# The entry of the last feed-forward stage of a GNN kernel: order of the normalisations, the last inverse root on VectorE, and the place of row sums, counts and transposes

## The chip, the cores and the metric

One NeuronCore of a Trainium2 chip runs the whole program in one launch. The metric is the device time of one execution in microseconds (us). Three executions of the kernel before took 1789.88, 1790.34 and 1791.08 us; the median, 1790.34 us, is the time to be beaten.

## The reference, cut to what matters

The program runs two layers on 3125 nodes with 256 features; each layer is a graph convolution and a feed-forward part (FFN). The change lies in the last FFN alone, which takes half of the rows, sends them through two matrix products, and leaves the others as they are:

```python
def _L1_ffn_ref(x, attention_mask, wr, br, w1, b1, w2, b2):      # x: normalised rows, (1, 3125, 256)
    weights = (jnp.einsum('bsd,do->bso', x, wr) + br)[..., 0]
    k = max(1, int(CAPACITY * s))                                # 1562
    kk = k - 1 if k > 1 else 1                                   # 1561 rows are taken
    _, idx = jax.lax.top_k(weights, k)
    sel_idx = idx[:, :kk]
    sel = jnp.take_along_axis(x, sel_idx[:, :, None], axis=1)
    h = jax.nn.gelu(jnp.einsum('bkd,dh->bkh', sel, w1) + b1)     # 256 -> 1024
    y = jnp.einsum('bkh,hd->bkd', h, w2) + b2                    # 1024 -> 256
    y = y * w_sel[..., None]
    processed = jnp.zeros_like(x).at[batch_idx, sel_idx].set(y)
    return processed + x
...
x = x + _L1_gnn_ref(_layernorm(x), edge_index, ...)              # _layernorm: (x - mean) / sqrt(var + 1e-5)
x = x + _L1_ffn_ref(_layernorm(x)[None], ...)[0]
```

So a taken row leaves as x + h + w * y (h its normalised row, w its router weight), any other as x + h.

## The kernel before, in words

The 3125 rows lie in SBUF as 25 tiles `X[:, t, :]` of 125 rows. Five tiles make a block; the last block is tiles 20 to 24 (`last`). The convolution ahead finishes the blocks in order. When four blocks are done, a search over the weights of these 20 tiles (`Choice`, run once in the convolution phase) picks 875 rows that are surely among the 1561, and GpSimd gathers the first 3 groups of 125 of them (`early_rows`, 260 values a row: 256 features, mean, inverse root, weight, one spare) by indirect DMA from `x_dram` (L2452). The last block then becomes ready, and `ffn_phase` (L2810) starts behind a barrier of all engines.

`ffn_phase` handles the taken rows in 13 tiles c in four groups, `GROUP`: group 0 is tiles 0 to 2 (gathered in the phase ahead), group 1 is tiles 3 to 6 (gathered at the start of this phase, L2897), group 2 is tiles 7 to 9 and group 3 is tiles 10 to 12, the last with 61 rows (both gathered once the second search has named the remaining 686 rows, L2904). Every engine has a queue in the order in which its code is written, and waits on semaphores:

- **SyncE (SP)** loads `b2` and `w2` (1024 KB, L2879), stores the last block of X to `x_dram` after `x_done` (L2882) and its mean, root and weight after `wt_done` (L2884), and stores the rows of the last two blocks to the output after `rest_done` (L2887).
- **GpSimd (POOL)** first clears the 30 semaphores of the phase ahead, one by one (`clear_past`, L2895), then issues the 4 gathers of group 1, waits for the second search (`ids_done`) and for the stores to `x_dram`, issues the 6 gathers of groups 2 and 3, and in the end scatters the 13 finished tiles to the output (L2909), after the stores of the rest.
- **VectorE (DVE)** prepares the last block (`full`: the activation of the convolution, L2946 and L2949; the sum into X, L2954; its mean and variance, L2957 and L2960), computes its weights (`row_weights`, L2110), and runs the second search: 8 rounds (`choice_round`, L2215) that fix 4 bits of the threshold each, then places of the rows (`choice_places`, L2249). `normalize(g)` (L2914) makes the normalised rows H of a group and then adds H to the gathered rows; `results(g)` (L2926) adds the bias, multiplies by the weight and adds the row; `rest_rows` (L2128) makes x + h for a whole block.
- **TensorE (PE)** runs, for each group, `transposes` (H to the layout that a product needs, into PSUM), `hidden` (8 blocks of 128 hidden units, 32 instructions, L3044) and `results` (8 units per tile, two instructions a unit, L3060). Between them stand the sums across partitions of the search: each round needs one small matmul (`choice_counts`, L2299), and the places need `choice_masks` (L2306, L2307) and `choice_ids` (L2315). The dictionaries in L3079 to L3081 say after which unit of a product each stands. TensorE's queue is in order, so a count that isn't ready holds up the product behind it.
- **ScalarE (ACT)** copies the transposed rows from PSUM to `HT` (`copies`), applies the GELU (L3008), and before the fifth block of group 0's `hidden` it computes the square root of the last block's variance (`last_root`, L2996).

The counts of the search write into PSUM bank 1 of `ps_t`, which the transposes use too; that is why `first_count` (L3070) also waits for group 1's copies.

## Time and profile before

The profiled execution itself took 1785.31 us; its span, from the first to the last instruction, is 1783.6 us.

| | us |
|---|---|
| median of three executions | 1790.34 |
| the profiled execution | 1785.31 |
| its span | 1783.6 |
| its last stage (`ffn_phase`), from the barrier at 1663.4 | 120.2 |
| TensorE busy, of the span | 1595.0 |
| VectorE busy, of the span | 1069.1 |
| ScalarE busy, of the span | 1093.6 |
| GpSimd busy, of the span | 81.4 |

A time in a row is counted from the span's start. "x3" at the end of a row says that three like instructions are merged in it, and the bracket behind gives the idle time of the engine ahead of it and what ended that. PEld is TensorE's weight load; SPq, POOLq and so on are the queues of those engines.

### The profile page before, as it was taken

Reading aid. Unit: us, or ns where it says so; the run is one execution under the profiler, and the core shown is the slowest. Engines: PE = TensorE matmul, PEld = TensorE weight load, DVE = VectorE, ACT = ScalarE, POOL = GpSimd, SP = SyncE. Lnnn points to the kernel's source line nnn. Section 1 sums busy time; section 2 is a strip of 40 time slices with the busy share of each in tenths; the row PEclk is TensorE's granted clock in tenths of the full one; section 3 lists DMA queues with packets and bytes.
Section 4 is the critical chain, followed back from the end, with each engine's and each line's share of the span. In section 5 each row is a group of like instructions: output and inputs, shape, how many; then the busy total and the mean of one; then the engine's idle time right before and its main releaser. Section 6 shows DMA issues by size and latency. Waiting matters only on the chain. (4 is left out here: it accounts for less than half of the span.)

```text
span 1783.6 us, 35614 instructions
## 1 busy us (share of the span) xinstructions
PE 1595.0 (89%) x11957; PEld 1403.6 (79%) x11957; DVE 1069.1 (60%) x1879; ACT 1093.6 (61%) x2002; POOL 81.4 (5%) x116
## 2 busy tenths in 40 slices
PE   5776777699999999998999799999999999997696
PEld 5666666599999999996666699987789998775455
DVE  5598889589999999996455311214241122677661
ACT  2387777688888888884334465565665555555221
POOL 3000000000000000002000100000000000021223
PEclk9888888699999999998999899999999999999798
DMA  7325555255030212203000244345554434564211
GB/s 205 90 70 158 158 175 150 81 157 122 16 97 22 71 40 60 52 1 87 1 0 0 58 124 122 106 123 135 131 138 123 123 105 123 140 178 125 62 46 37
DMA packets 134300, 170.03 MB, mean 95 GB/s; under 512 B 17104, under 2 KB 125829, under 8 KB 134178
## 3 DMA queue, kind: packets, MB, share of 16 engines
q1 hardware_dynamic: 124268, 155.61, 32.3%
q0 software_dynamic: 6368, 9.36, 2.1%
q10 hardware_dynamic: 3542, 3.46, 0.8%
q8 instruction: 73, 1.20, 0.3%
q14 instruction: 49, 0.40, 0.1%
HBM read 114.58 MB, written 53.76 MB: 94 GB/s over the span
## 5 line engine op out<-in xcount | busy, mean ns | idle before, releaser
L1611 PE MATMUL ps_sets<-arena,kinds_mem 125*125 125x195 bf16 (+1 forms) x2500 | 447.0, 247 | 24.8 <-DVE kinds_mem L1370 16.7
L1354 ACT ACTIVATE kinds_mem<-ed_rows,es_mask 125x625 bf16<-125x625 f32 x500 | 366.9, 810 | 59.2 <-PE ps_sets L1617 31.1
L1617 PE MATMUL ps_sets<-arena,kinds_mem 125*125 125x195 bf16 (+1 forms) x2300 | 396.7, 248 | 0.0
L1611 PEld LDWEIGHTS ps_sets<-arena,kinds_mem 125*125 125x125 bf16 x2500 | 342.4, 137 | 31.7 <-DVE kinds_mem L1370 23.6
L2779 ACT ACTIVATE onewide<-ring 125x625 fp32r (+1 forms) x350 | 239.7, 721 | 180.4 <-PE oneps L2508 106.7
L1617 PEld LDWEIGHTS ps_sets<-arena,kinds_mem 125*125 125x125 bf16 x2300 | 308.1, 134 | 0.0
L2480 PE MATMUL oneps<-onewide,parts_a 125*128 125x376 f32 (+1 forms) x2000 | 294.3, 309 | 9.0 <-DVEq L2567 7.6
L2480 PEld LDWEIGHTS oneps<-onewide,parts_a 125*128 125x128 f32 x2000 | 292.3, 190 | 10.1 <-DVEq L2565 7.9
L2508 PE MATMUL oneps<-oneparts_b,onewide 125*125 125x512 f32 x1125 | 263.7, 395 | 0.0
L2508 PEld LDWEIGHTS oneps<-oneparts_b,onewide 125*125 125x125 f32 x1125 | 207.6, 185 | 54.6 <-DVE onefull L2639 2.1
L1362 DVE TENSOR_TENSOR kinds_mem<-kinds_mem,blk 125x2500 bf16<-125x2500 bf16 x120 | 182.4, 1520 | 33.6 <-ACT kinds_mem L1354 28.5
L729 DVE TENSOR_TENSOR X<-iota_mem,cut_mem 128x2500 bf16<-128x2500 bf16 x125 | 178.2, 1459 | 14.7 <-issue 14.3
L1370 DVE TENSOR_TENSOR kinds_mem<-blk,kinds_mem 125x2500 bf16<-125x2500 bf16 (+1 forms) x110 | 167.5, 1523 | 8.2
L829 PE MATMUL ps_hist<-X 128*125 128x125 bf16 x1250 | 121.9, 255 | 45.7 <-DVE X L729 44.5
L829 PEld LDWEIGHTS ps_hist<-X 128*125 128x125 bf16 x1250 | 103.9, 165 | 59.3 <-DVE X L729 29.8
L2776 ACT ACTIVATE onewide<-ring 125x625 fp32r (+1 forms) x125 | 89.9, 720 | 72.2 <-PE oneps L2480 61.8
L2616 DVE COPY onemeansT<-oneps 128x375 f32<-128x375 f32 (+1 forms) x40 | 17.5, 479 | 189.8 <-PE oneps L2480 189.8
L774 ACT ACTIVATE kinds_mem<-ps_tr 125x500 f32 (+3 forms) x175 | 92.1, 568 | 0.7 <-PE ps_tr L839 0.6
L764 ACT ACTIVATE blk<-ps_hist 125x375 f32 (+3 forms) x150 | 60.4, 471 | 35.5 <-PE ps_hist L829 25.8
L2648 DVE TENSOR_SCALAR onefull<-oneps_w,oneinv 125x256 f32<-125x256 f32 x50 | 22.4, 480 | 82.8 <-PE oneps_w L2540 79.8
L839 PE MATMUL ps_tr<-ident_bf,blk 125*125 125x125 bf16 x375 | 53.0, 268 | 19.3 <-ACT kinds_mem L774 19.2
L2035 PE MATMUL ps_fm<-hT_moe,moe_w 128*128 128x313 f32 (+1 forms) x240 | 67.1, 432 | 2.7 <-ACT moe_a L1953 2.7
(452 smaller groups left out, 1837.6 us busy)
## 6 DMA issues: line engine op xcount, KB each, us to landing
ring<-counts SPq DMA_DIRECT2D x50, 683.6 KB
ring<-countsT SPq DMA_DIRECT2D x45, 683.6 KB
countsT<-kinds_mem SPq DMA_DIRECT2D x25, 683.6 KB
blk<-counts SPq DMA_DIRECT2D x20, 546.9 KB
counts<-blk SPq DMA_DIRECT2D x3, 3418.0 KB
counts<-kinds_mem SPq DMA_DIRECT2D x2, 3418.0 KB
ed_rows<-ed_dram SPq DMA_DIRECT2D x16, 273.4 KB
ring<-counts SPq DMA_DIRECT2D x50, 79.3 KB
```

Source lines behind the costliest of these rows:

```text
L729: v.tensor_tensor(out=hot[:, u, :, :, :, :].rearrange("q g e r c -> q (g e) r c"), in0=k.iota_rep[:, :, :, :], in1=k.cutG[:, bass.ds(i * U ...
L774: a.activation(tr[:, bass.ds(i % 2, 1), r * TQ * P:(r * TQ + n) * P].rearrange("p a c -> p (a c)"), ps_tr[0:P, r % 2, 0:n * P], ACT.Copy). ...
L829: last = t_.matmul(ps[0:P, PAIR[u], b, s * P:(s + 1) * P], col_hot[:, u, gg, :, c], row_hot[:, u, gg, :, c], start=(c == 0), stop=(c == 1))
L1354: return k.nc.scalar.activation(kinds_of(k)[:, slot, 0, :], k.ed_b[:, h, :], ACT.Relu, scale=MASK_SCALE, bias=k.es_mask[:, t, h:h + 1])
L1362: return k.nc.vector.tensor_tensor(out=kinds[:, lo:hi, 0, :], in0=kinds[:, lo:hi, 0, :], in1=k.blk[:, t0:t0 + n, :], op=ALU.min)
L1370: return k.nc.vector.tensor_tensor(out=kinds[:, lo:hi, 1, :], in0=k.blk[:, t0:t0 + n, :], in1=kinds[:, lo:hi, 0, :], op=ALU.subtract)
L1611: t_.matmul(out[0], kind[0], z[0], start=(t == 0), stop=False)
L1617: last = t_.matmul(out[1], kind[1], z[1], start=False, stop=(t == T - 1))
L2480: last = t_.matmul(ps[:, bank, 0:c1 - c0], rows[:, t % T, part * F + f * 128:part * F + (f + 1) * 128], wide[:, t % RF, c0:c1], start=(t = ...
L2508: last = t_.matmul(ps[0:P, kk, :], tile, rows[:, t % T, 0:2 * F], start=(t == 0), stop=(t == TB - 1))
L2776: a.activation(wide[:, t % RF, :], tile, ACT.Copy, accum_out=row_sums[:, bass.ds(i, 1), s, w:w + 1].rearrange("p a c -> p (a c)")).then_in ...
L2779: a.activation(wide[:, t % RF, :], tile, ACT.Copy).then_inc(wide_done, 1)
```

## The change

The diff does eight things, all in `ffn_phase`:

1. GpSimd issues group 1's gathers first and clears the semaphores behind them.
2. `normalize` makes H alone; the sums of H into the gathered rows become `add_rows`, which is called later.
3. `normalize(0)` is the first thing that VectorE does in the phase; before, it stood behind the work on `full`.
4. The copy of the last block's mean and variance to `k.MV` goes; `x_done` follows the variance.
5. The square root leaves ScalarE, with its semaphore. VectorE computes the inverse root itself in `last_weights`: an integer first guess and three Newton steps of three instructions, each with a drain. The weight is written to `stat` and to `wcol` by two instructions side by side.
6. `add_rows(0)` and `add_rows(1)` stand on either side of `results(0)`, `normalize(2)` stands ahead of the first `rest_rows`, and `add_rows(2)` and `add_rows(3)` follow `normalize(3)`.
7. The counts stand later in group 0's `results` (after units 5, 11, 17, 23 instead of 1, 7, 13, 19, 23) and otherwise in group 1's `hidden`; the masks follow its last block and the ids stand after unit 11 of `results(1)` instead of unit 7.
8. `transposes(3)` stands between `hidden(2)` and `results(2)` instead of behind `results(2)`.

```diff
--- before.py
+++ after.py
@@ -2839,7 +2839,9 @@
         w2 = sb("f_w2", [128, HB8, F], FP32)
         b2 = sb("f_b2", [P, F], FP32)
         A = sb("f_a", [128, HB8, QB], FP32)
-        std = sb("f_std", [P, T], FP32)
+        half = sb("f_half", [P, U], FP32)
+        root_i = sb("f_root_i", [P, U], I32)
+        square = sb("f_square", [P, U], FP32)
         st = sb("f_bn_st", [P, U, 6], FP32)
         mv = sb("f_bn_mv", [P, U, 2], FP32)
         warm = sb("f_warm", [P, 1], FP32)
@@ -2856,7 +2858,7 @@
         ps_o = pb("f_ps_o", [128, 2, 2, 512], FP32)
         spare = ps_t[0:P, 1, :]
         s.put_sums(spare[:, 0:NR * NQ], spare[:, NR * NQ:NR * NQ + 4 * T], spare[:, NR * NQ + 4 * T:NR * NQ + 4 * T + 2 * (NT - NTS)])
-        std_done, x_done, wt_done = sem("f_std_done"), sem("f_x_done"), sem("f_wt_done")
+        x_done, wt_done = sem("f_x_done"), sem("f_wt_done")
         x_stored, w_in, b_in = sem("f_x_stored"), sem("f_w_in"), sem("f_b_in")
         rows_in = [k.early_in, *(sem(f"f_rows_in{g}") for g in range(1, NGR))]
         rest_done, rest_stored = sem("f_rest_done"), sem("f_rest_stored")
@@ -2892,10 +2894,10 @@
             @block.gpsimd
             def _(pool):
                 g_ = nc.gpsimd
-                clear_past(k, pool)
                 for c in range(GROUP[1][0], NTS):
                     g_.indirect_dma_start(out=rows(c), out_offset=None, in_=k.x_dram[0:SURE_T * P, :],
                                           in_offset=bass.IndirectOffsetOnAxis(ap=row_ids(c), axis=0)).then_inc(rows_in[1], 16)
+                clear_past(k, pool)
                 pool.wait_ge(s.ids_done, 1)
                 pool.wait_ge(x_stored, 48)
                 for g in range(EARLY_GROUPS, NGR):
@@ -2918,10 +2920,41 @@
                         x = rows(c)
                         v.tensor_scalar(H[0:ROWS[c], c, :], x[:, 0:F], x[:, F:F + 1], x[:, F + 1:F + 2], ALU.subtract, ALU.mult).then_inc(h_ready, 1)
                     v.drain()
+
+                def add_rows(g):
+                    t0, n = GROUP[g]
                     for c in range(t0, t0 + n):
                         x = rows(c)
                         v.tensor_tensor(out=x[:, 0:F], in0=x[:, 0:F], in1=H[0:ROWS[c], c, :], op=ALU.add)
                     v.drain()
+
+                def last_weights():
+                    mean, root = k.stat[:, last, 0], k.stat[:, last, 1]
+                    v.tensor_scalar(half[:, :], mv[:, :, 1], EPS, None, ALU.add)
+                    v.tensor_copy(mean, mv[:, :, 0])
+                    v.drain()
+                    v.tensor_scalar(root_i[:, :], half[:, :].bitcast(I32), 1, None, ALU.logical_shift_right)
+                    for u in range(U):
+                        t = L * U + u
+                        v.scalar_tensor_tensor(out=junk[:, u, :], in0=X[:, t, :], scalar=k.stat[:, t, 0:1], in1=k.wr_b[:, :],
+                                               op0=ALU.subtract, op1=ALU.mult, accum_out=k.dot[:, t:t + 1])
+                    v.drain()
+                    v.tensor_scalar(root_i[:, :], root_i[:, :], -1.0, float(0x5f3759df), ALU.mult, ALU.add)
+                    v.drain()
+                    v.tensor_copy(root, root_i[:, :].bitcast(FP32))
+                    v.drain()
+                    for _ in range(3):
+                        v.scalar_tensor_tensor(out=square[:, :], in0=root, scalar=-0.5, in1=root, op0=ALU.mult, op1=ALU.mult)
+                        v.drain()
+                        v.tensor_tensor(out=square[:, :], in0=square[:, :], in1=half[:, :], op=ALU.mult)
+                        v.drain()
+                        v.scalar_tensor_tensor(out=root, in0=square[:, :], scalar=1.5, in1=root, op0=ALU.add, op1=ALU.mult)
+                        v.drain()
+                    v.tensor_tensor(out=k.dot[:, last], in0=k.dot[:, last], in1=root, op=ALU.mult)
+                    v.drain()
+                    v.tensor_scalar(k.stat[:, last, 2], k.dot[:, last], k.br_b[:, 0:1], None, ALU.add)
+                    v.tensor_scalar(s.wcol[:, last], k.dot[:, last], k.br_b[:, 0:1], None, ALU.add)
+                    v.drain().then_inc(wt_done, 1)
 
                 def results(g):
                     t0, n = GROUP[g]
@@ -2939,6 +2972,7 @@
                                                    op0=ALU.mult, op1=ALU.add)
                         v.drain().then_inc(y_done, len(tiles))
 
+                normalize(0)
                 choice_start(v, s)
 
                 v.tensor_scalar(keep[:, :], k.early_pos[:, :], SURE - 0.5, None, ALU.is_gt)
@@ -2949,8 +2983,6 @@
                 v.scalar_tensor_tensor(out=full, in0=full, scalar=0.0, in1=tmp[:, :, :], op0=ALU.max, op1=ALU.add)
                 v.drain()
                 v.tensor_tensor(out=s.wcol[:, 0:SURE_T], in0=keep[:, :], in1=lowest[:, :], op=ALU.add)
-                normalize(0)
-
                 v.tensor_tensor(out=X[:, last, :], in0=X[:, last, :], in1=full, op=ALU.add)
                 v.drain()
                 for u in range(U):
@@ -2959,23 +2991,24 @@
                 for u in range(U):
                     v.bn_aggr(out=mv[:, u, :], in_=st[:, u, :])
                 v.drain()
-                v.tensor_copy(k.MV[:, last, :], mv[:, :, :])
-                v.drain().then_inc(x_done, 1)
+                v.nop().then_inc(x_done, 1)
                 normalize(1)
-                row_weights(dve, std_done, 1, v, k, std, L, junk)
-                v.tensor_copy(s.wcol[:, last], k.stat[:, last, 2])
-                v.drain().then_inc(wt_done, 1)
+                last_weights()
                 for r in range(NR):
                     choice_round(dve, v, k, s, r)
                 choice_places(dve, v, k, s, pos, ids)
 
                 dve.wait_ge(b_in, 16)
+                add_rows(0)
                 results(0)
+                add_rows(1)
+                normalize(2)
                 rest_rows(v, k, L - 1, rest[:, 0:U, :])
-                normalize(2)
                 rest_rows(v, k, L, rest[:, U:2 * U, :])
                 v.nop().then_inc(rest_done, 1)
                 normalize(3)
+                add_rows(2)
+                add_rows(3)
                 for g in range(1, NGR):
                     results(g)
 
@@ -2993,17 +3026,10 @@
                                                 ps_t[:, b, i * KF * P:(i + 1) * KF * P].rearrange("p (q c) -> p q c", c=P)[:, :, 0:m], ACT.Copy)
                         done.then_inc(ht_ready, 1)
 
-                def last_root():
-                    act.wait_ge(x_done, 1)
-                    a.activation(std[:, last], k.MV[:, last, 1], ACT.Sqrt, bias=k.eps[:, 0:1])
-                    a.drain().then_inc(std_done, 1)
-
                 def hidden(g):
                     n = cols(g)
                     for o in range(HB8):
                         m = HB8 * g + o
-                        if g == 0 and o == 4:
-                            last_root()
                         act.wait_ge(f_done, m + 1)
                         a.activation(A[:, o, 0:n], ps_f[:, m % 2, 0:n], ACT.Gelu_apprx_tanh, bias=b1[:, o:o + 1]).then_inc(f_out, 1)
 
@@ -3076,12 +3102,14 @@
                 hidden(0)
                 transposes(1)
                 pe.wait_ge(w_in, 16)
-                results(0, {1: first_count, 7: count(1), 13: count(2), 19: count(3), 23: count(4)})
-                hidden(1, {1: count(5), 3: count(6), 4: count(7), 6: lambda: choice_masks(pe, t_, k, s)})
-                results(1, {HB8 - 1: lambda: choice_ids(pe, t_, s)})
+                results(0, {5: first_count, 11: count(1), 17: count(2), 23: count(3)})
+                hidden(1, {0: count(4), 2: count(5), 4: count(6), 6: count(7), 7: lambda: choice_masks(pe, t_, k, s)})
+                results(1, {HB8 + 3: lambda: choice_ids(pe, t_, s)})
+                transposes(EARLY_GROUPS)
                 for g in range(EARLY_GROUPS, NGR):
-                    transposes(g)
                     hidden(g)
+                    if g + 1 < NGR:
+                        transposes(g + 1)
                     results(g)
 
 
```

## Rows read from the trace of the kernel before

**Rows 1.** Chain of waits, its products: start, us, engine, tile, line, count.

```profile
1682.79 0.85 PE f_ps_t L3031 x8
1699.26 3.46 PE f_ps_f L3044 x8
1708.78 1.78 PE f_ps_f L3044 x4
1711.32 3.72 PE f_ps_o L3060 x16
1715.04 1.45 PE f_ps_t L2315 x25
1716.49 10.46 PE f_ps_o L3060 x48
1728.39 10.36 PE f_ps_f L3044 x32
1739.40 10.62 PE f_ps_o L3060 x48
1751.36 8.67 PE f_ps_f L3044 x32
```

**Rows 2.** Timeline of the entry: start, us, engine, line, operation, idle before.

```profile
1663.52 0.11 DVE L2210 MEMSET f_run<- 125x64 f32 x1 [4.16 <-PEq L2376]
1663.71 0.88 DVE L2946 TENSOR_SCALAR f_rest<-cut_mem,x_slope 125x1280 f32<-125x1280 f32 x1
1666.50 1.16 DVE L2919 TENSOR_SCALAR f_h<-ring 125x256 f32<-125x256 f32 x3
1666.95 1.51 PE L3031 MATMUL f_ps_t<-ident,f_h 125*128 125x125 f32 x6 [13.45 <-DVE f_h L2919]
1668.92 1.49 DVE L2954 TENSOR_TENSOR X<-X,cut_mem 125x1280 f32<-125x1280 f32 x1
1669.06 9.22 PE L3044 MATMUL f_ps_f<-f_hT,ffn_w 128*128 128x375 f32 x24 [0.59 <-ACT f_hT L2992]
```

**Rows 3.** Timeline of TensorE behind ScalarE's root.

```profile
1680.00 2.79 PE L3044 MATMUL f_ps_f<-f_hT,ffn_w 128*128 128x375 f32 x8 [1.72 <-ACT f_a L3008]
```

**Rows 4.** Windows: stretch, its length, busy PE, PEld, DVE, ACT, POOL, granted clock, DMA.

```profile
1669.06:1671.90 2.84, 2.84 (x5) 1.69 (x6) 2.77 (x6) 0.00 (x0) 2.23 (x3) 0.50 0.60 171
1671.90:1675.80 3.90, 3.90 (x14) 2.39 (x13) 0.94 (x7) 1.72 (x3) 1.08 (x1) 1.00 0.61 146
```

**Rows 5.** Timeline of the gathers; last row: DMA issues, us to landing.

```profile
1658.37 1.21 POOL L2452 DMA_INDIRECT ring<-x_dram,early_ids  x1 [0.30 <-issue]
1666.36 1.20 POOL L2897 DMA_INDIRECT ring<-x_dram,early_ids  x1 [6.79 <-issue]
1671.78 1.21 POOL L2897 DMA_INDIRECT ring<-x_dram,early_ids  x1 [0.30 <-issue]
1676.82 1.38 DVE L2919 TENSOR_SCALAR f_h<-ring 125x256 f32<-125x256 f32 x4 [3.84 <-DMA ring<-x_dram,early_ids]
f_w<-in_L_ffn_w_dram SPq DMA_DIRECT2D x1, 1024.0 KB, 8.7
```

**Rows 6.** Timeline of the weights on VectorE, up to the first search round.

```profile
1680.05 0.48 DVE L2117 SCALAR_TENSOR_TENSOR f_rest<-X,x_stat,router_w 125x256 f32<-125x256 f32 x1
1682.35 0.17 DVE L2122 TENSOR_TENSOR x_dot<-x_dot,x_stat 125x5 f32<-125x5 f32 x1
1683.19 0.55 DVE L2222 TENSOR_TENSOR f_ge<-f_wcol,step 125x375 bf16<-125x375 f32 x1
```

**Rows 7.** Timeline of the search rounds: threshold read (DVE) and count (PE).

```profile
1684.79 0.17 DVE L2229 TENSOR_SCALAR_CACHE_REDUCE f_ind<-f_ps_t 125x15 f32<-125x15 f32 x1 [0.43 <-PE f_ps_t L2299]
1687.67 0.22 PE L2299 MATMUL f_ps_t<-f_cnt_b,ones_b 125*125 125x15 bf16 x1 [0.23 <-DVEq L2227]
1693.33 0.17 DVE L2229 TENSOR_SCALAR_CACHE_REDUCE f_ind<-f_ps_t 125x15 f32<-125x15 f32 x1 [0.55 <-PE f_ps_t L2299]
1695.56 0.22 PE L2299 MATMUL f_ps_t<-f_cnt_b,ones_b 125*125 125x15 bf16 x1 [0.44 <-DVEq L2227]
```

**Rows 8.** Timeline behind the ids: group 2's normalisation, and the last scatters.

```profile
1724.97 1.18 DVE L2919 TENSOR_SCALAR f_h<-f_rows_in 125x256 f32<-125x256 f32 x3 [0.62 <-DMA f_rows_in<-x_dram,f_ids]
1769.91 1.18 POOL L2909 DMA_INDIRECT out_dram<-f_rows_in,f_ids  x1 [17.06 <-DVEq L2940]
```

## The prediction

> **What bounds the kernel now.** The page comes first: TensorE is busy for 89% of the span, and the change lies wholly in its last 120 us. What is read from there on is that stage: the chain of waits, then the timeline and the windows. The chain is a row of TensorE's products, one behind the other: `hidden` (`f_ps_f`), `results` (`f_ps_o`), `hidden`, `results` [rows 1]. So time is won in four places only: where TensorE starts late, where it stands still in group 0, where it waits for the search, and at the joints between groups.
>
> TensorE's first work is the transposes at 1666.95, behind the normalisation at 1666.50, and VectorE had been at work since 1663.52 on other things [rows 2]. The second place is the wait of 1.72 us for ScalarE, ended at 1680.00 [rows 3]. Third comes VectorE's own line: group 1's rows (1676.82), the weights, the first comparison of the search (1683.19), then eight rounds [rows 5 to 7]. Whoever is later at a count, TensorE or VectorE, sets it.
>
> All sums are made in the profiled execution: 1785.31 us, 1.7 us of it around the span of 1783.6. The median of the runs is 5.0 us above it; I take the difference that the sum gives off that median, since the two executions share their code.
>
> **TensorE's side.** The three normalisations of group 0 move from 1666.50 to 1663.52: 2.98 us earlier [rows 2]. Their rows must be there by then. The last of their gathers was issued at 1658.37; a gather of this phase took 1676.82 - 1671.78 = 5.04 us from issue to use, which gives 1663.41 [rows 5]. So they are just there. Transposes then start at 1663.97 and `hidden(0)` at 1669.06 - 2.98 = 1666.08.
>
> `hidden(0)` lasts 1682.79 - 1669.06 = 13.73 us before [rows 1, 2]. The same 32 instructions take 10.36 in group 2 [rows 1]. The clock was at 0.50 for the first 2.84 us, while TensorE ran behind a long idle time, and at 1.00 from 1671.90 [rows 4], which costs half of it, 1.42. So 13.73 - 10.36 - 1.42 = 1.95 us is ScalarE's root with its two table loads, and goes. I leave the cold start as long as it was: `hidden(0)` ends at 1666.08 + 11.78 = 1677.86, 4.93 us earlier. Group 1's transposes (0.85) and six units of `results(0)` at 10.62/24 = 0.44 us [rows 1] bring TensorE to the first count at 1677.86 + 0.85 + 2.66 = 1681.37.
>
> **VectorE's side.** GpSimd now clears its 30 semaphores after the gathers; nothing else waits for it until the ids. From the phase's first instruction to its first gather there were 1666.36 - 1663.52 = 2.84 us [rows 2, 5]; a little is the start of the gather itself, so I take 2.7. Moved as they are, the four gathers land at 1676.82 - 2.7 = 1674.1. Bounds: 1676.8, if they move by nothing, and 1671.5, since VectorE isn't free sooner. Before, it was idle for 3.84 us ahead of 1676.82 [rows 5], so from 1672.98; of its work up to there the sums of group 0, three instructions on the tiles that take the normalisation 1.16 [rows 2], and the copy to `MV`, a small one, 0.28 (below), move away.
>
> One thing speaks against this. L2946 handles 1280 elements in 0.88 us where L2954 takes 1.49 for as many [rows 2]: a faster mode. Before, it ran while GpSimd was clearing; now it stands among the gathers. Their issues spread over 1671.78 - 1666.36 = 5.42 us before [rows 5], beside other instructions, so that the rows can't tell what L2946 does to them. The Trainium skill (SBUF — State Buffer, "Who interferes with whom") says that VectorE in a mode that uses two ports blocks GpSimd from the shared port for the whole instruction, and with it the writing of a gather's descriptors. By that rule the gathers land up to 0.88 us later than I say, and without it as I say; that is rival (e).
>
> From landing on: four normalisations, 1.38 and a drain, 1.45 [rows 5]. The sums of group 1 are gone from here. `last_weights` isn't in the trace; I build it from the nearest rows. Small dependent instructions follow each other at (1683.19 - 1682.35)/3 = 0.28 us [rows 6]. Five row sums and one small instruction take 1682.35 - 1680.05 = 2.30. So: the variance plus EPS with the copy beside it 0.28; sums and shift 2.30; the integer guess and its copy 0.56; nine Newton instructions 2.52; the product 0.28; the two last side by side 0.36. That is 6.3 us. Bounds: 4.8 if the 14 steps of 0.28 cost only the 0.17 in which such an instruction is busy [rows 6]; 10.1 if each costs as much as one on 256 elements with a drain, some 0.55 [rows 6]. The work is on 125x5, as in the three rows whose step I took, so 6.3 stands.
>
> The first comparison is at 1674.1 + 1.45 + 6.3 = 1681.85. From it to the first threshold read it takes 1684.79 - 1683.19 = 1.60, and the count stands 0.26 ahead of the read [rows 6, 7]. So the first count runs at 1683.19. TensorE was there at 1681.37: it waits 1.8 us. VectorE is the later one, and more than a third of what TensorE wins ahead is given back here. The cold start and a late first instruction of TensorE are covered by this wait too.
>
> **The rounds.** From the first read the second count is ready after 1687.67 - 1684.79 = 2.88 us [rows 7], at 1686.33; TensorE, six units later, would be there at 1685.9. Then six units with a count, 2.74, are longer than a round, 1695.56 - 1693.33 = 2.23 from read to count and 0.26 to the next read [rows 7], so TensorE sets counts 2 and 3: 1689.05 and 1691.8. Count 4 stands one block of `hidden(1)` later (3.46/2 = 1.73 [rows 1]), at 1693.5, ready at 1691.8 + 0.26 + 2.23 = 1694.3: 0.8 us of wait. Counts 5, 6 and 7 follow at 3.47 each, 1704.7; VectorE is early for each. The last block ends at 1706.45, and `results(1)` starts 0.76 later, behind the last GELU (its 1710.56 to 1711.32 of before), at 1707.2 instead of 1711.32 [rows 1]: 4.1 us earlier.
>
> **The ids.** Masks stand one block later and ids four units later. Between them lay one block, 0.76 and 8 units (1.73 + 0.76 + 3.72 = 6.2 [rows 1]); now 0.76 and 12 units, 6.3. The one-hots are as ready as before. The ids end at 1707.2 + 5.5 + 1.45 = 1714.1 against 1716.49 [rows 1]. From there group 2's gathers take what they took, 1724.97 - 1716.49 = 8.48 [rows 1, 8], to 1722.6; TensorE has 20 units left, 8.7 us, until 1722.8. Normalising (1.18), the last transposes and the copy (together some 0.6) make `hidden(2)` start at 1724.4 instead of 1728.39: 4.0 us earlier. VectorE has `add_rows(0)`, `results(0)` and `add_rows(1)` in that gap: 13 instructions on 256 elements at 0.55 or less, 7.2 us, which the 8.48 cover.
>
> **Groups 2 and 3.** Between the end of `hidden(2)`, 1738.75, and the start of `hidden(3)`, 1751.36, lie 12.61 us, of which `results(2)` takes 10.62 [rows 1]. The transposes (0.86) now fill the wait for the last GELU (0.65) and the copies run beside `results(2)`: 12.61 - 10.62 - 0.9 = 1.1 us won. Group 3's normalisation stands behind group 2's (1.18) and both `rest_rows`, ten instructions on 256 elements at some 0.4 and two on 1280 at 1.49 [rows 2, 8]: 8.3 us, so it starts near 1731 and is done by 1732.2; `hidden(2)` ends at 1734.8. `rest_done` is hardly earlier than before, but GpSimd idles 17.06 us ahead of the last scatters [rows 8], which covers that. Behind `results(3)` nothing changes, bar one semaphore less to clear (0.1 at most).
>
> **Sum.** 4.0 + 1.1 = 5.1 us: 1790.34 - 5.1 = 1785.2 us.
>
> **Rivals.** (a) The gathers gain nothing: `w2`, 1024 KB, issued at the phase's start, is on its way for 8.7 us [rows 5] and shares the DMA engines with them, so that they land at 1676.8 as before. For it: their issues move from the end of that load towards its beginning. Against: before, too, the first and the last of them (1666.36, 1671.78) were issued while it ran. Every us that they are late is a us at the first count: 5.1 - 2.7 = 2.4 won, 1787.9.
>
> (b) Slower: the gathers move only once `w2` has landed, at 1663.5 + 8.7 = 1672.2. Then the last lands between 1672.2 + 5.42, their spread, and another 5.04 later: 1677.6 to 1682.7, say 1680.2. At 1679.2 the whole gain is gone; from there the change loses, 1.0 us at 1680.2: 1791.3. Against: in the two windows up to 1675.8, with gathers and other transfers under way, the DMA engines are busy for 0.60 and 0.61 [rows 4], not full.
>
> (c) The Newton steps cost their upper bound, 10.1 instead of 6.3: 1.3 won, 1789.0. Against: no small instruction in the rows takes that long.
>
> (d) The gathers land at the lower bound, as their issues go faster or fewer transfers stand in their way. Then TensorE is the later one at the first count, and the wait of 1.8 goes: 1783.4.
>
> (e) L2946 holds GpSimd for its 0.88 us: 4.2 won, 1786.1.
>
> **How the numbers follow.** Forecast 0.48, (a) 0.15, (b) 0.07, (c) 0.05, (d) 0.12, (e) 0.10, others 0.03. About 0.2% (3.6 us) is what a measurement of this kernel can tell from no change. The forecast, (d) and (e) are beyond it, at 0.70, of which the forecast's own edge takes 0.02; (a) and (c) are within, and half of (b). Faster 0.68, same 0.25, slower 0.07. The range reaches from (d), where TensorE's own line ends the gain, past (a): 1783.2 to 1788.4; it leaves out (b) and (c).
>
> **What would show it.** Right: transposes near 1664; no table load in `hidden(0)`; group 1's normalisation near 1674; the first count waiting for VectorE by some 2 us; `hidden(2)` near 1724.4; no gap between `results(2)` and `hidden(3)`. Wrong: a normalisation later than 1676, Newton instructions above 0.3 us, or a wait at the ids.

## The result, and the profile after

| kernel | median, us | lowest to highest, us | runs | ratio to before [95%] |
|---|---|---|---|---|
| before | 1787.56 | 1784.73 to 1791.08 | 9 | |
| after | 1781.41 | 1780.95 to 1784.91 | 9 | 0.9968 [0.9957, 0.9979] |
| before, the first three of its runs | 1790.34 | 1789.88 to 1791.08 | 3 | |

The change makes the kernel faster by 0.32%, or 5.7 us of 1787.56 [3.8 to 7.7]; the two medians themselves are 6.15 apart. Forecast were 5.1 us and 1785.2 us, in a range of 1783.2 to 1788.4. The gain came; the time lies below the range, as the level that I took the gain off was too high. So there are two questions: where the gain came from, and what makes the level.

The stage of the change, counted from ScalarE's table load at its start (1663.44 before, 1664.85 after) to the end of the span, takes 120.15 us before and 114.84 after: 5.31 us less. Its points, in us from that start:

| point | before | forecast | after |
|---|---|---|---|
| first transposes | 3.52 | 0.53 | 0.51 |
| first gather issued; last | 2.93; 8.34 | 0.2; 5.6 | 0.80; 5.66 |
| group 1's normalisation | 13.38 | 10.7 | 10.47 |
| first comparison | 19.75 | 18.41 | 17.94 |
| first count | 21.10 | 19.75 | 19.29 |
| `results(1)` | 47.88 | 43.8 | 43.83 |
| `hidden(2)` | 64.95 | 61.0 | 61.26 |
| `hidden(3)` | 87.92 | 82.8 | 82.73 |

The timeline of the kernel after, at the entry of the stage (start, us, engine, line, operation, idle before), answers [rows 2, 3, 5]:

```profile
1664.89 1.08 DVE L2921 TENSOR_SCALAR f_h<-ring 125x256 f32<-125x256 f32 x3 [4.32 <-PEq L2376]
1665.36 1.51 PE L3057 MATMUL f_ps_t<-ident,f_h 125*128 125x125 f32 x6 [10.64 <-DVE f_h L2921]
...
1665.64 1.19 POOL L2898 DMA_INDIRECT ring<-x_dram,early_ids  x1 [4.86 <-POOLq L2376]
...
1666.22 0.60 DVE L2979 TENSOR_SCALAR f_lowest<-early_pos 125x20 f32<-125x20 f32 x1
1666.30 1.18 DVE L2980 TENSOR_SCALAR f_rest<-cut_mem,x_slope 125x1280 f32<-125x1280 f32 x1
...
1667.46 13.13 PE L3070 MATMUL f_ps_f<-f_hT,ffn_w 128*128 128x375 f32 x32 [0.59 <-ACT f_hT L3025]
...
1670.51 1.37 POOL L2898 DMA_INDIRECT ring<-x_dram,early_ids  x1 [0.30 <-issue]
...
1675.32 1.38 DVE L2921 TENSOR_SCALAR f_h<-ring 125x256 f32<-125x256 f32 x4 [2.19 <-DMA ring<-x_dram,early_ids]
```

The normalisation is VectorE's first work now, and the transposes follow at once. `hidden(0)` is one row of 32 matmuls: the wait of [rows 3] is gone. The windows of the same stretch (length, busy PE, PEld, DVE, ACT, POOL, granted clock, DMA), to be held against [rows 4]:

```profile
1667.46:1673.00 5.54, 5.54 (x9) 3.19 (x10) 5.25 (x15) 0.71 (x2) 3.81 (x3) 0.50 0.88 234
1673.00:1680.43 7.43, 7.43 (x24) 4.32 (x23) 4.68 (x24) 3.31 (x6) 0.00 (x0) 0.99 0.38 112
```

The clock was at 0.50 for 5.54 us of `hidden(0)` instead of 2.84. It rose some 8.2 us into the stage, before 8.46: TensorE began 3 us earlier, and the rise stayed nearly where it was. Then the weights and the first count, in the timeline after [rows 6, 7]:

```profile
1679.88 0.17 DVE L2947 SCALAR_TENSOR_TENSOR f_square<-x_stat 125x5 f32<-125x5 f32 x1
...
1680.12 0.17 DVE L2949 TENSOR_TENSOR f_square<-f_square,f_half 125x5 f32<-125x5 f32 x1
...
1682.79 0.55 DVE L2222 TENSOR_TENSOR f_ge<-f_wcol,step 125x375 bf16<-125x375 f32 x1
...
1684.14 0.19 PE L2299 MATMUL f_ps_t<-f_cnt_b,ones_b 125*125 125x15 bf16 x1
...
1685.27 0.16 DVE L2237 TENSOR_TENSOR f_sel_f<-f_sel_f,f_found 125x1 f32<-125x1 f32 x1 [0.43 <-issue]
...
1687.60 0.22 PE L2299 MATMUL f_ps_t<-f_cnt_b,ones_b 125*125 125x15 bf16 x1 [0.58 <-DVEq L2227]
```

The row of the first count has no idle time before it: TensorE comes to it just as VectorE has it ready. The joints, in TensorE's timeline after [rows 1]:

```profile
1708.68 5.45 PE L3086 MATMUL f_ps_o<-f_w,f_a 128*125 128x256 f32 x24 [0.68 <-ACT f_a L3034]
...
1726.11 10.35 PE L3070 MATMUL f_ps_f<-f_hT,ffn_w 128*128 128x375 f32 x32 [0.63 <-ACT f_hT L3025]
1736.29 0.85 PE L3057 MATMUL f_ps_t<-ident,f_h 125*128 125x125 f32 x6
1737.12 10.62 PE L3086 MATMUL f_ps_o<-f_w,f_a 128*125 128x256 f32 x48
1747.58 8.55 PE L3070 MATMUL f_ps_f<-f_hT,ffn_w 128*128 128x311 f32 x32
```

From `hidden(2)` on nothing waits up to the end of `hidden(3)`.

### The profile page after: what moved, and what is told of

It reads as the page before. It is cut to its first block and busy times, and to the rows that moved or that the text cites. A ratio compares the mean times of both kernels' runs of the same rounds, so it can differ in the third digit from the quotient of the medians.

```text
span 1779.7 us, 35628 instructions
## 1 busy us (share of the span) xinstructions
PE 1597.2 (90%) x11957; PEld 1405.4 (79%) x11957; DVE 1070.2 (60%) x1890; ACT 1090.4 (61%) x1999; POOL 80.9 (5%) x116
## 3 DMA queue, kind: packets, MB, share of 16 engines
q10 hardware_dynamic: 3542, 3.46, 0.8%
## 5 line engine op out<-in xcount | busy, mean ns | idle before, releaser
L829 PE MATMUL ps_hist<-X 128*125 128x125 bf16 x1250 | 122.0, 256 | 43.8 <-DVE X L729 42.6
L2648 DVE TENSOR_SCALAR onefull<-oneps_w,oneinv 125x256 f32<-125x256 f32 x50 | 22.4, 480 | 82.8 <-PE oneps_w L2540 79.8
```

The costliest lines, as they stand in the source:

```text
L829: last = t_.matmul(ps[0:P, PAIR[u], b, s * P:(s + 1) * P], col_hot[:, u, gg, :, c], row_hot[:, u, gg, :, c], start=(c == 0), stop=(c == 1))
```

## The experiments

Theories of the gain. T: two lines, VectorE's (gathers, weights) and TensorE's (transposes, `hidden(0)`), meet at the first count, and whichever a change makes later sets the stage. Against it stand two rivals. One is that each part adds its own term; that is R in the expectations of `warm`, `sums_early`, `norm_late` and `rows_back`. The other is that TensorE alone sets the stage; that is U, and R in the expectations of `warm2` and `warm2_sums`. A single whole time can't judge them, as below; lengths of the last stage can, since the kernel before taken twice gave 120.15 and 120.29 us, the changed one 114.84 and 114.95.

**The same kernels again.** No edit.

> The kernel before once more, to see how much its time moves by itself. Theory A (the level): the executions of one kernel differ by several us ahead of the last stage, where the granted clock falls and rises in the first 360 us; then this kernel timed against itself gives a ratio within 0.1% of 1, its single times spread over some 6 us (1784 to 1791), the last stage, from its barrier to the end of the span, lasts 120.2 us within 1, and the stretch ahead of it (1663.4 us in the first profile) differs by 1 to 4 us. Rival B: the last stage itself varies (its cold start moves with the clock's phase), so that it lasts 118 to 123 us and the stretch ahead stays within 0.5 us of 1663.4.

> The changed kernel once more. Theory A: the last stage lasts 114.9 us within 1 again, that is 5.3 less than before, the gain against the kernel before is 5 to 6 us (0.30%, ratio 0.997), and the absolute time lies wherever the kernel before lies on this chip, less that. Rival B: part of the measured gain of 0.32% is chance in the level, and the ratio comes out nearer to 0.9985 or to 0.995.

The kernel before against itself: 1787.25 us (12 runs, 1783.31 to 1789.95) to 1786.83 (23 runs, 1782.45 to 1792.61), ratio 1.0004 [0.9992, 1.0015]. The changed one: 1783.98 (1778.43 to 1785.79), ratio 0.9981 [0.9968, 0.9995]. Equal kernels are 10 us apart from run to run, twice what is to be measured, and their last stages 0.15 us. The spread lies ahead of the stage: in executions with the same code up to there, the last stage starts between 1660.70 us (`counts_back`) and 1665.43 (`rows_back`).

The stage lengths are A's, but not all of A's numbers came. The second execution of the kernel before starts its last stage at 1663.26 us, 0.18 from the first and not 1 to 4; the single times spread over 10 us and not 6; and 0.9981 lies nearer to B's 0.9985 than to A's 0.997. So part of the 0.32% may be chance in the level, and the 5.3 us rest on the lengths of the stage.

**A single term of VectorE's line.** The row sums and the first operands of the root go ahead of the wait for the second gather:

```
-                normalize(1)
-                last_weights()
+                last_sums()
+                normalize(1)
+                last_weights()
```

> The variance plus EPS and the five row sums of last_weights stand ahead of normalize(1), where VectorE waits 2.2 us for the gathers. VectorE's first comparison then comes some 2.2 us earlier. Theory T: TensorE is still at the first count only at 1684.1 (cold start), so the stage is shorter by 0.0 to 0.3 us (114.7). Rival R: shorter by 2.0 to 2.3 us (112.8).

Its timeline at the first count:

```profile
1679.89 0.55 DVE L2222 TENSOR_TENSOR f_ge<-f_wcol,step 125x375 bf16<-125x375 f32 x1
...
1683.35 0.17 DVE L2229 TENSOR_SCALAR_CACHE_REDUCE f_ind<-f_ps_t 125x15 f32<-125x15 f32 x1 [2.28 <-PE f_ps_t L2299]
```

The comparison comes at 15.87 us of the stage instead of 17.94, and VectorE then stands for 2.28 us: the stage takes 114.67, 0.2 less, where adding terms (R) asked for 2.0 to 2.3. As T has it, what one line gains alone is given back at the meeting point.

**A single term of TensorE's line.** Unused products behind the last counts of the stage before, to have the clock up at `hidden(0)`:

```
+                    for _ in range(14):
+                        t_.matmul(ps_w[0:P, 0, 128:128 + F], k.ident[:, 0:P], W[:, 0, 0, :], start=True, stop=True)
```

> 14 extra products of TensorE on constants at the end of the phase ahead, results unused, so that the clock is up when the last stage begins. The cold start of hidden(0) (13.13 us against 10.36 warm) then goes, 2.8 us. Theory T (at the first count the later of TensorE's and VectorE's lines decides): VectorE's count is ready at 1684.04, TensorE was there at 1684.14, so TensorE now waits some 2.5 us there and the last stage is shorter by 0.1 to 0.3 us only (114.7). Rival R (each part adds its own term): the stage is shorter by 2.5 to 2.8 us (112.2).

It tells nothing of T and R: the granted clock was at 1.00 ahead of the stage, fell at 1667.0, after TensorE had stood for 2.0 us ahead of the transposes and while it stood for 0.75 more behind them, and `hidden(0)` was as slow as after. The stage took 115.1 us. The second form has seventeen such products, and more around the transposes:

```
+                keep_busy(1)
                 transposes(0)
+                keep_busy(2)
```

> The changed kernel with unused products added on TensorE: seventeen behind the last counts of the stage before, one ahead of and two behind the transposes of the first group, all into words that nothing reads (this is all they add; the outputs stay what they are). If the granted clock stays at 1.00 through hidden(0), its 64 matmuls take about 10.5 us instead of 13.1 and TensorE is at the first count 2.6 us earlier. Theory T (both engines reach the first count together in the changed kernel, 1684.04 VectorE, 1684.14 TensorE): the last stage stays at 114.7 to 115.0 us, since VectorE's comparison does not move. Theory R (TensorE alone sets the first count): 112.2 us. Theory C (a wait of 2.6 us ahead of the first count takes the clock to 0.50 again, as the wait of 4.15 us did where the table was cleared first): 116 to 117 us, with the twelve matmuls behind the first count 0.43 us apart instead of 0.21.

Now `hidden(0)` takes 10.19 us, and the stage 117.15: 2.3 longer than that of the changed kernel. Its timeline and a window of it:

```profile
1685.67 0.24 PE L2299 MATMUL f_ps_t<-f_cnt_b,ones_b 125*125 125x15 bf16 x1 [3.43 <-DVEq L2227]
1685.76 5.46 PE L3089 MATMUL f_ps_o<-f_w,f_a 128*125 128x256 f32 x12
```

```profile
1686.00:1690.00 4.00, 4.00 (x10) 3.13 (x11) 2.21 (x12) 0.00 (x0) 0.00 (x0) 0.50 0.00 2
```

TensorE came to `results(0)` 3.0 us earlier in the stage, waited 3.43 us for VectorE, and behind that wait the clock was at 0.50: the twelve products take 5.46 us, against 2.83 after. Theory C foresaw this, 0.15 us short; T alone (114.7 to 115.0) missed it by 2.2, as it has no term for the clock, and TensorE alone (112.2) by 5. So a line that is too early can cost more than it gains.

**Both lines together** (`warm2_sums`). The sums early, and the products of the second form:

> The same unused products, and the sums and the first two operands of the root ahead of the wait for the second gather, which alone brought the first comparison 2.1 us earlier and the stage 0.2 us. Theory T (two lines of equal length meet at the first count): now both are shorter, and the last stage takes 112.4 to 112.9 us, 2.0 to 2.4 less than the changed kernel, where each alone gives 0 to 0.3. Theory R (TensorE alone): the same 112.2 us as the unused products alone. If the clock falls again in spite of the products: 114.7 us. The whole time should then be 2 us below that of the changed kernel, a ratio of 0.9957 to 0.9965 to the kernel before.

```profile
1682.81 0.55 DVE L2222 TENSOR_TENSOR f_ge<-f_wcol,step 125x375 bf16<-125x375 f32 x1
...
1684.16 0.19 PE L2299 MATMUL f_ps_t<-f_cnt_b,ones_b 125*125 125x15 bf16 x1 [0.93 <-DVEq L2227]
```

TensorE waits 0.93 us, the clock stays at 1.00, and the stage takes 112.78: 2.06 less, where one part gave 0.2 and the other -2.3. That is T, within its bounds. TensorE alone is out: it would have given the same length with the sums early and without, and not 112.78 and 117.15. The time of 1778.82 us (six runs), ratio 0.9954 [0.9938, 0.9969], lies a little below what T gave.

**The parts of the change, one undone at a time.** First group 0's normalisation, behind VectorE's other work again:

```
-                normalize(0)
                 choice_start(v, s)
...
+                normalize(0)
                 v.tensor_tensor(out=X[:, last, :]
```

> normalize(0) back behind the work on full, all else as in the changed kernel (its last stage: 114.9 us). TensorE's transposes then start 3.0 us later, but the clock rises at the same place (8.2 to 8.7 us into the stage in five executions), so that hidden(0) ends only 1.6 us later. VectorE's line is as long as it was. Theory T (at the first count the later of the two lines decides): the stage is longer by 1.4 to 1.8 us (116.5). Rival R (each part adds its own term, 2.98): longer by 3.0 (117.9).

```profile
1670.86 11.97 PE L3070 MATMUL f_ps_f<-f_hT,ffn_w 128*128 128x375 f32 x32 [0.60 <-ACT f_hT L3025]
```

```profile
1673.80:1674.10 0.30, 0.30 (x1) 0.06 (x1) 0.00 (x0) 0.30 (x1) 0.00 (x0) 0.50 0.58 204
1674.30:1675.00 0.70, 0.70 (x4) 0.44 (x3) 0.00 (x0) 0.04 (x1) 0.00 (x0) 1.00 0.81 201
```

116.66 us, 1.8 more, at T's upper bound; adding terms (R) asked for 3.0. The transposes are 2.94 later; `hidden(0)` then takes 11.97 us instead of 13.13, as the clock rises only some 0.8 us later, 9.0 us into the stage. The cold start gives back 1.2 of the three.

Then the clearing of semaphores, ahead of the gathers again:

```
                 g_ = nc.gpsimd
+                clear_past(k, pool)
                 for c in range(GROUP[1][0], NTS):
...
-                clear_past(k, pool)
                 pool.wait_ge(s.ids_done, 1)
```

> GpSimd clears its semaphores ahead of group 1's gathers again, all else as in the changed kernel. The gathers land up to 2.7 us later and VectorE's first comparison with them. Theory T: TensorE and VectorE came to the first count within 0.1 us of each other, so nearly all of it is lost there: the stage is longer by 2.3 to 2.8 us (117.5). Rival U (TensorE's line alone decides, VectorE has slack): 115.0 to 115.5.

```profile
1667.68 2.10 POOL L2899 DMA_INDIRECT ring<-x_dram,early_ids  x1 [6.88 <-issue]
...
1673.24 1.20 POOL L2899 DMA_INDIRECT ring<-x_dram,early_ids  x1 [0.30 <-issue]
...
1679.44 1.38 DVE L2921 TENSOR_SCALAR f_h<-ring 125x256 f32<-125x256 f32 x4 [6.75 <-DMA ring<-x_dram,early_ids]
...
1688.25 0.24 PE L2299 MATMUL f_ps_t<-f_cnt_b,ones_b 125*125 125x15 bf16 x1 [4.15 <-DVEq L2227]
1688.34 5.39 PE L3086 MATMUL f_ps_o<-f_w,f_a 128*125 128x256 f32 x12
```

```profile
1688.40:1692.40 4.00, 4.00 (x11) 3.13 (x11) 2.27 (x12) 0.00 (x0) 0.00 (x0) 0.50 0.01 2
```

120.59 us, 5.7 more; both theories missed. The last gather is issued 2.8 us later, and its rows are used 1679.44 - 1673.24 = 6.20 us behind the issue instead of 4.81, so that the first count comes 4.2 us later. The rest is the same as above: behind a wait of 4.15 us the products run at 0.50, and the second count comes 5.32 us behind the first instead of 3.46. Why the gather was on its way for 1.4 us longer stays open. In the other executions in which VectorE waited for it, it was from issue to use for 4.1 to 5.8 us. The store of the last block (L2884) was issued 0.48 us ahead of the last gather here and 2.67 behind it after; no run tests whether that matters.

Then the additions of the rows ahead of the comparison again:

```
                 normalize(0)
+                add_rows(0)
...
                 normalize(1)
+                add_rows(1)
                 last_weights()
...
-                add_rows(0)
                 results(0)
-                add_rows(1)
```

> add_rows(0) and add_rows(1) directly behind normalize(0) and normalize(1) again. The first (1.2 us) falls into VectorE's wait of 2.2 us for the gathers; the second (1.5 us) does not. Theory T: longer by 1.3 to 1.6 us (116.3). Rival R (both add up): longer by 2.7 (117.6). Rival U: 115.0 to 115.3.

115.82 us, 1.0 more, which is short of T's 1.3: the first count comes 1.6 later, TensorE waits 1.61 for it without the clock falling, and the round behind it is 0.35 shorter, since the 0.43 us that VectorE stood at L2237 for nothing the profile names are absent.

Then the search's counts as they stood in TensorE's order before:

```
-                results(0, {5: first_count, 11: count(1), 17: count(2), 23: count(3)})
+                results(0, {1: first_count, 7: count(1), 13: count(2), 19: count(3), 23: count(4)})
```

(and the counts, masks and ids of group 1 likewise)

> Counts, masks and ids at their places of before, all else as in the changed kernel. TensorE meets the first count four units (1.8 us) earlier and must wait for VectorE there, with the four units still ahead of it. Theory T: results(1) starts 1.5 to 1.8 us later, the ids at about the same time, group 2 some 1.0 to 1.7 us later: 116.2. Rival V (places don't matter, the rounds' length decides): 114.7 to 115.1.

116.96 us, 2.1 more, beyond T's 1.4: TensorE waits 1.56 us for the first count and 0.51 at the eighth, where it didn't wait after, and `results(1)` starts 2.5 later.

Then the root on ScalarE again (and the Newton steps out of `last_weights`):

```
+                    dve.wait_ge(std_done, 1)
+                    v.reciprocal(root, square[:, :])
...
+                        if g == 0 and o == 4:
+                            act.wait_ge(x_done, 1)
+                            a.activation(square[:, :], mv[:, :, 1], ACT.Sqrt, bias=k.eps[:, 0:1])
```

> The changed kernel with the inverse root taken back to ScalarE's square root and a reciprocal. Theory T (TensorE's line, with ScalarE's wait for the statistics in it, sets the first count): hidden(0) stalls by about 1.95 us as in the kernel before and the last stage takes 116.6 to 116.9 us. Rival (the Newton steps lie on VectorE's line and that line decides): the comparison comes 2.6 us earlier and the stage takes 114.1 to 114.8 us. A third: the stall falls into the stretch of clock 0.50 and moves the clock's rise, then up to 118 us.

```profile
1676.87 1.28 ACT L3025 ACT_TABLE_LOAD   x1
1678.16 0.30 ACT L3025 ACTIVATE f_square<-f_bn_mv,x_eps 125x5 f32<-125x5 f32 x1
1678.55 1.28 ACT L3028 ACT_TABLE_LOAD   x1
...
1680.47 2.79 PE L3064 MATMUL f_ps_f<-f_hT,ffn_w 128*128 128x375 f32 x8 [1.71 <-ACT f_a L3028]
```

116.53 us, 1.7 more: TensorE waits out two table loads, as in [rows 3]. VectorE's comparison was 2.3 us earlier, for nothing. T, to 0.1, and the rival by which VectorE's line decides (114.1 to 114.8) is out.

Last, group 3's transposes behind `results(2)` again:

```
-                transposes(EARLY_GROUPS)
                 for g in range(EARLY_GROUPS, NGR):
+                    transposes(g)
                     hidden(g)
-                    if g + 1 < NGR:
-                        transposes(g + 1)
                     results(g)
```

> The changed kernel with the transposes of the last group behind results(2) again. Forecast of the prediction: the distance from hidden(2) to hidden(3) grows by 1.1 us and the last stage takes 115.9 us. From the traces of the two kernels (22.97 against 21.47 us between these two points): 1.5 us more, 116.3 us. Rival (scatters and results of the last group end the stage, TensorE's order does not): 114.8 to 115.0 us.

```profile
1736.32 10.62 PE L3086 MATMUL f_ps_o<-f_w,f_a 128*125 128x256 f32 x48 [0.66 <-ACT f_a L3034]
1746.78 0.85 PE L3057 MATMUL f_ps_t<-ident,f_h 125*128 125x125 f32 x6
1748.28 3.94 PE L3070 MATMUL f_ps_f<-f_hT,ffn_w 128*128 128x311 f32 x14 [0.64 <-ACT f_hT L3025]
```

116.48 us, 1.6 more; from `hidden(2)` to `hidden(3)` it is 22.97 us as before, instead of 21.47. Both waits that the move fills (0.66 for the last GELU, 0.64 for the copies) stand in the rows.

The parts cost 1.8, 5.7, 1.0, 2.1, 1.7 and 1.6 us when undone, 13.9 together, where the whole change brings 5.3: on lines that meet, the cost of undoing a part is not its share. The copy to `MV` and the place of `normalize(2)` were not undone by themselves.

**The level.** The fourteen profiled executions up to here have one code up to 1640 us, and can be laid upon each other. In the first 40 us they part: the matmuls of the first projection (L549) start at one pace and go on at about twice that pace from some point on. The delay is largely still there at 1000 us in most of them, where the executions lie up to 4.3 us behind the earliest.

| change of pace, us behind the first of these matmuls | executions | lag behind the earliest at the fourth reciprocal (L336), us |
|---|---|---|
| 1.1 | before | 0 |
| 2.5 to 2.7 | 4, after among them | 0.7 to 1.6 |
| 4.9 to 5.0 | 3 | 1.9 to 2.3 |
| 7.7 to 7.8 | 2 | 3.5 to 4.0 |
| 10.1 to 10.25 | 4 | 4.2 to 4.75 |

The matmuls of that line in the earliest, the kernel before, and in the latest, the one with `normalize(0)` late (count, durations min/median/max in ns, first and last start):

```profile
L549 PE MATMUL ps_z<-wT,hT_batch x37: 379/379/768, 32.8 to 45.9; 128*125 128x256 f32 x37
```

```profile
L549 PE MATMUL ps_z<-wT,hT_batch x23: 379/634/770, 33.3 to 46.0; 128*125 128x256 f32 x23
```

In the same time 37 against 23, at 379 against 634 ns. The windows give the granted clock as 1.00 in both, so here the durations tell the pace and that column doesn't.

Up to 1.1 us of the lags in the table are there before these matmuls, at the third reciprocal. From it to the fourth it is 40.09 - 33.35 = 6.74 us in the earliest and 44.84 - 33.91 = 10.93 in the latest, so that the pace itself parts them by 4.2.

At the entry of the last stage the order is another. The four of the table's last row enter it at 1665.13 to 1665.43 us, the earliest, the kernel before, at 1663.44, and `counts_back`, 2.3 us behind it at the fourth reciprocal, at 1660.70. So the pace at the start makes a part of the level at most, and other places give and take as much.

To see if the pace makes the level of the timed runs, unused products were put ahead of the projection in the kernel before (`keep_busy(2)` and `keep_busy(6)` likewise around the first transposes):

```
+                def keep_busy(n):
+                    for _ in range(n):
+                        t_.matmul(ps_z[:, 2, 256:512], w_rows[:, 0, 0:128], w_rows[:, 0, :], start=True, stop=True)
+
+                pe.wait_ge(w_loaded, 16)
+                keep_busy(6)
                 pe.wait_ge(rows_ready, 1)
```

> The kernel before, with unused products on TensorE ahead of its first projection (six ahead of the first counts of the entry, two and six around the first transposes, into words that nothing reads; they are all that is added). In the fourteen profiled executions the projections' matmuls (L549) run 0.43 us apart at first and 0.21 later; the change of pace comes 1.1, 2.5 to 2.7, 5, 7.7 or 10.1 us behind the first of them, and all later work of the execution keeps the delay, 0 to 4.7 us against the earliest. Theory L (this pace sets the level of an execution, and the median of three runs lay high for that): the matmuls are 0.21 us apart within 1 us of the first, the third reciprocal behind the first projection comes 6.5 to 7.1 us after the one ahead of it instead of 6.7 to 10.9, the runs of this kernel lie within about 5 us instead of 10, and its median is 2 to 3 us below that of the kernel before, ratio 0.9983 to 0.9989. Rival M (the level comes from many places): same median within 1 us, the same width of 8 to 10 us.

The unused products ahead of the projection in the timeline, and then its matmuls:

```profile
27.62 3.84 PE L509 MATMUL ps_z<-w_rows 128*128 128x256 f32 x12
```

```profile
L556 PE MATMUL ps_z<-wT,hT_batch x38: 379/379/460, 32.7 to 45.8; 128*125 128x256 f32 x38
```

No matmul of the projection is slow any more, and the fourth reciprocal (the third of the expectation's count) comes 5.87 us behind the one ahead of it, against 6.74 in the earliest of the fourteen and L's 6.5 to 7.1. 1782.61 us (six runs, 1780.28 to 1783.04) against 1788.97 (eleven, 1783.31 to 1792.73), ratio 0.9964 [0.9950, 0.9978]. The products win 6.4 us; M's forecast of the same median is out. But this is more than L's 2 to 3, and more than the pace can account for: over the fourteen executions the two reciprocals are 8.8 us apart in the mean, 2.9 more than here. The runs lie 2.8 us apart, against 9.4 in the eleven of the kernel before; six runs show little of a width, though, and the nine of the changed kernel lay 4.0 apart without these products. Up to 1006 us the profiled execution is 0.3 us ahead of that of before, which was the earliest of the fourteen; 2.5 more it wins between 1006 and 1024, where a stage begins with TensorE idle and the clock at 0.50 (the rise comes between 1012 and 1016, before between 1016 and 1020), and 1.5 at 1610, where the clock falls for some us before and doesn't here. That these follow from the products isn't shown; it is one execution, and others differ at these places too: `counts_back`, without the products, wins 1.9 us on before between 1006 and 1024 and has no fall at 1610 either. So M's idea, a level from many places, is not out, and what makes the rest of the 6.4 stays open. The same on the best kernel so far:

> The changed kernel with the row sums ahead of the wait for the second gather and unused products ahead of hidden(0), which alone gave 0.9954 of the kernel before, and the products ahead of the first projection too. Theory L: 2 to 3 us below that, ratio 0.9937 to 0.9943, a median of about 1776 us, the runs within about 5 us. Rival M: 0.9950 to 0.9958.

Its edit is that of `warm2_sums` with the `keep_busy` lines above. 1774.57 us (six runs, 1772.85 to 1776.65), ratio 0.9921 [0.9906, 0.9935], beyond L's range on the fast side: the fastest kernel of this study. Its last stage takes 112.6 us, as in `warm2_sums` (112.78), so that what is won besides lies ahead of the stage.

## Why the prediction was wrong in its time and right in its gain

**The step that failed is the base.** "I take the difference that the sum gives off that median": 1790.34, from three runs. Later runs of the same kernel have medians of 1786.8 (23 runs), 1787.6 (11) and 1789.0 (11), and the three lay near the top of their spread of 10 us. The working had the sign of it, the profiled execution 5.0 us below the median, and passed over it "since the two executions share their code". They do, and the first projection's pace alone parts equal code by 4.2 us. Off 1787.56 the same sum gives 1782.5, and a range as wide would hold 1781.41. The range held the bounds of the change and none for the level, which was the largest unknown. The time missed by luck too: the changed kernel taken again has a median of 1783.98, inside the range.

**TensorE's side.** The transposes came 3.01 us earlier, as forecast (2.98), and the stall of 1.95 went. "I leave the cold start as long as it was" was wrong: 5.54 us at 0.50 instead of 2.84, since the rise did not move with the start. `hidden(0)` was to take 11.78 us and took 12.97 up to the transposes, and with the transposes and products behind it TensorE reached the first count 1.4 us later than forecast.

**VectorE's side.** The gathers were used 2.9 us earlier (2.7 forecast), though the first was issued only 2.1 earlier: the issues spread over 4.86 us instead of 5.42, and the last was used 4.81 behind its issue instead of 5.04. `last_weights`: 5.99 us (6.3), its Newton steps 0.24 apart (0.28). My sentence that it isn't in the trace was wrong in part: the same Newton sequence runs in the kernel before at 831.74 to 834.89, in steps of 0.24, and would have spared the bounds of 4.8 and 10.1. The first count came 0.46 earlier than forecast. "TensorE waits 1.8 us" was wrong: it doesn't wait, since both terms moved against each other. The gain at this point is VectorE's, as forecast; the cover that I named for the cold start ("covered by this wait too") is what kept the missed term from costing.

**The rounds and the rest.** The second count stands 3.46 us behind the first instead of 3.14, by the unexplained 0.43 at L2237, and TensorE doesn't wait 0.8 at count 4 but 0.51. `hidden(2)` started 3.7 us earlier (4.0): from group 2's normalisation to it 2.23 us passed instead of 1.18 and "some 0.6". The joint gave 1.5 us (1.1), the term I sized by the waits less an allowance for what the move adds. Together 5.2, by the end 5.3 (5.1). That the sum came so near is in part luck: 0.46 won at the first count and 0.4 at the joint stand against 0.3 lost in the second round and 0.3 ahead of `hidden(2)`.

**The rivals.** (a) and (b), late gathers, and (c), slow Newton steps, didn't come. (d) came in half: no wait at the first count, but from TensorE's slowness, so without its gain. (e): GpSimd was hardly held. Its first gather took 1.19 us beside L2980, the old L2946, which took 1.18 instead of the 0.88 of [rows 2]. The Trainium skill (SBUF — State Buffer, "Who interferes with whom") says that of two that want the shared port the one that issued first keeps it for its instruction; GpSimd had begun 0.66 us earlier here, and it is VectorE that got longer, by 0.30: the trace agrees with that rule, which I had read from the other side. The small instruction ahead of L2980, L2979, took 0.60 us instead of 0.17 (as in the kernel before and in `clear_first`, with no gather beside it) and ended as the gather's issue did (1666.82 and 1666.83). The second gather, begun 0.35 us before L2980 ended, took 1.42: there it was GpSimd that was held, by some 0.2.

## What to carry to other kernels

Before a forecast of some us, lay several executions of the same kernel upon each other and see where they part: a base from three runs can be off by more than half of the change, as here (2.8 of 5.3 us). Where two engines' lines meet, work out both to the meeting point, and expect that shortening one alone gains nothing, or loses, if the other engine's wait lets the clock fall; shorten both. A cold start of TensorE is priced from the place where the clock rises in the trace and not from its length.

## What the runs showed of the hardware

The rise of the clock stayed at 8.1 to 9.0 us of the last stage, in twelve executions without unused products ahead of that stage, while TensorE's first work there moved by 3 us: 8.1 to 8.6 where that work came at 0.5 us, 8.5 to 9.0 where it came at 3.5. Behind waits of 3.43 and 4.15 us at the first count the products ran at 0.50, behind 0.93, 1.56 and 1.61 at 1.00.

A gather's issue on GpSimd took 1.18 to 1.21 us at its shortest. Where it began while VectorE was within an instruction on 1280 elements, it took longer by nearly what was left of that instruction. With 0.85, 1.01 and 1.04 us left it took 1.92 (the third of the kernel before, beside L2954), 2.06 (`rows_back`) and 2.10 (the first of `clear_first`, beside L2983); with 0.29 to 0.36 left, 1.34 to 1.42. Two issues of 1.38 and 1.56 us, the second of the kernel before and of `rows_back`, grew without such an instruction ahead of them.
